# Attention 1: where the maxima's items stand among the scores and the values of a step

## What was changed

Two edits. In `PLAN` of groups 2 to 7 the transpose `n` of chunk 0 stands two items later, behind the first two `f` items. And `parts` no longer cuts a step's items into thirds: two (three from seven items on; a `z` comes on top) stand behind the first two scores, two (three from eight on) behind the last two, and only what is left between values and last two scores.

```diff
         for gg in range(2, NG0):
             t0 = 12 * (gg - 1)
             plan([("q", gg, 0), ("q", gg, 1)], (t0 - 2, t0 - 1), (1, 1))
-            plan(diagonal(gg, 0) + [("n", gg, 0)] + full(gg) + diagonal(gg, 1) + [("n", gg, 1)],
+            plan(diagonal(gg, 0) + full(gg)[:2] + [("n", gg, 0)] + full(gg)[2:] + diagonal(gg, 1) + [("n", gg, 1)],
                  range(t0 + 3, t0 + 15), (4, 4, 3, 3, 3, 3, 4, 4, 5, 5, 1, 1))
...
             if len(x) == 1 and x[0][0] == "n":
                 return [], [], x
-            k = (len(x) + 2) // 3
-            return x[:k], x[k:2 * k], x[2 * k:]
+            z = 1 if x and x[0][0] == "z" else 0
+            m = len(x) - z
+            k = z + (2 if m < 7 else 3)
+            j = len(x) - min(2 if m < 8 else 3, max(0, len(x) - k))
+            return x[:k], x[k:j], x[j:]
```

## The computation

```python
x = x + _L0_attn_a_ref(_layernorm(x, axis=-1), Wq, Wkv_down, Wk_up, Wv_up, Wout)
...
q_blhd = jnp.einsum('bld,dhk->blhk', x_bld, Wq)
latent_bll = jnp.einsum('bld,dc->blc', x_bld, Wkv_down)
k_blhd = jnp.einsum('blc,chk->blhk', latent_bll, Wk_up)
v_blhd = jnp.einsum('blc,chk->blhk', latent_bll, Wv_up)
attn = jnp.einsum('bqhd,bkhd->bhqk', q_blhd, k_blhd) / jnp.sqrt(HD)
attn = jax.nn.softmax(jnp.where(mask, attn, neg_inf), axis=-1)
y_blhd = jnp.einsum('bhqk,bkhd->bqhd', attn, v_blhd)
return jnp.einsum('bqhd,hdo->bqo', y_blhd, Wout)
```

## The kernel as it stood

| | before |
|---|---|
| time, median of 3 runs | 2025.33 us (2019.01 to 2029.76) |
| the profiled execution | 2027.12 us |
| its span | 2025.3 us |
| TensorE busy in the span | 1784.8 us (88%) |
| VectorE busy | 1596.5 us (79%) |
| ScalarE busy | 1192.3 us (59%) |
| GpSimd busy | 955.7 us (47%) |
| granted TensorE clock, mean | 0.951 |

### Profiler output for the unedited kernel

One profiled execution on the slowest core, in us unless ns is written; L12 is line 12 of the kernel. 1 busy time (PEld: TensorE's weight loads), 2 busy tenths in 40 slices (PEclk: granted clock), 3 DMA queues, 4 the chain that ended last, 5 costly groups with the idle time before them and its releaser, 6 DMA issues.

```text
span 2025.3 us, 33172 instructions
## 1 busy us (share of the span) xinstructions
PE 1784.8 (88%) x12499; PEld 1215.2 (60%) x12499; DVE 1596.5 (79%) x2099; ACT 1192.3 (59%) x2056; POOL 955.7 (47%) x386
## 2 busy tenths in 40 slices
PE   6899999887798987799999888889887777899999
PEld 5444454446455656677887555555555555678887
DVE  4566656528698988678876899999999999887777
ACT  2355444533697843446655667767777766655554
POOL 3266655612197951010000288878889889600000
PEclk9799999989799988799999999999999999999999
DMA  3111112000122220101100000000001000111000
GB/s 89 33 33 33 33 33 50 16 12 1 45 84 94 94 68 1 35 28 37 32 16 1 1 2 2 1 1 2 2 1 33 1 2 1 33 32 32 17 16 22
DMA packets 39555, 53.98 MB, mean 27 GB/s; under 512 B 6179, under 2 KB 22790, under 8 KB 39398
## 3 DMA queue, kind: packets, MB, share of 16 engines
q1 hardware_dynamic: 38870, 50.82, 9.0%
q10 hardware_dynamic: 528, 1.05, 0.2%
HBM read 37.83 MB, written 1.18 MB: 19 GB/s over the span
## 4 chain that ended last, share of the span: by engine, by line
PE 54%; issue 18%; DVE 18%; POOL 5%; ACT 3%; DMA 1%; SPq 0%; DVEq 0%; ACTq 0%; POOLq 0%; PEldq 0%
PE ps L46 10%; PE ps L47 9%; PE ps L48 9%; DVE negm L2724 7%; PE ps L1697 3%; PE ps L532 3%; PE ps L548 3%; PE ps L581 2%; PE ps L573 2%; DVE AF L2731 2%; PE ps L1685 2%; PE ps L2636 1%; POOL AR_plain L2529 1%; PE ps L2553 1%; DVE AF L825 1%
## 5 line engine op out<-in xcount | busy, mean ns | idle before, releaser
L2724 DVE TENSOR_REDUCE negm<-ps 128x64 bf16<-128x1024 f32 x256 | 301.8, 1213 | 20.1 <-PE ps L2627 20.0
L2529 POOL TENSOR_TENSOR AR_plain<-AF 128x2048 f32<-128x2048 f32 x64 | 261.7, 4094 | 31.5 <-ACT AF L2680 31.3
L46 PE MATMUL ps<-XH,AR 128*128 128x512 f32 x616 | 255.9, 415 | 23.4 <-DVE XL L251 5.9
L2688 ACT ACTIVATE AF<-ps 128x1024 f32<-128x1024 f32 x192 | 196.4, 1023 | 133.1 <-PE ps L2636 131.8
L755 POOL TENSOR_TENSOR AF<-AF 128x2048 f32<-128x2048 f32 (+3 forms) x52 | 184.7, 3551 | 179.1 <-ACT AF L695 176.2
L47 PE MATMUL ps<-XL,AR 128*128 128x512 f32 x616 | 245.5, 399 | 0.0
L48 PE MATMUL ps<-XH,AR 128*128 128x512 f32 x616 | 245.4, 398 | 0.0
L695 ACT ACTIVATE AF<-ps 128x512 f32<-128x512 f32 (+1 forms) x304 | 154.0, 576 | 147.4 <-PE ps L532 69.0
L2636 PE MATMUL ps<-negm,ident_bf 128*128 128x512 bf16 x512 | 161.3, 398 | 81.0 <-DVE negm L2724 80.6
L2731 DVE TENSOR_REDUCE AF<-AF 128x128 f32<-128x2048 f32 x96 | 218.4, 2275 | 0.0
L285 POOL TENSOR_SCALAR var_eps<-mv 128x8 f32<-128x8 f32 x10 | 4.2, 420 | 355.3 <-DVE mv L262 355.2
(11 more groups left out here) (329 smaller groups left out, 4199.2 us busy)
## 6 DMA issues: line engine op xcount, KB each, us to landing
AF<-scan_c_rows SPq DMA_DIRECT2D x32, 512.0 KB, 3.7
AR<-AR SPq DMA_DIRECT2D x96, 128.0 KB, 2.4
AF<-in_L_ffn_Wg_dram SPq DMA_DIRECT2D x21, 256.0 KB, 2.7
AF<-in_L_ffn_Wu_dram SPq DMA_DIRECT2D x21, 256.0 KB, 3.1
AF<-in_L_ffn_Wd_dram SPq DMA_DIRECT2D x21, 256.0 KB, 3.8
AF<-in_L_attn_a_Wq_dram SPq DMA_DIRECT2D x1, 512.0 KB, 4.0
AF<-in_L_attn_a_Wout_dram SPq DMA_DIRECT2D x1, 512.0 KB, 8.9
lnt<-in_L_ffn_W_fc_dram SPq DMA_DIRECT2D x2, 256.0 KB, 6.9
```

The lines of the kernel that those rows point to most:

```text
L46: pe.matmul(out, ah, bh, start=start, stop=False)
L2529: pool.tensor_tensor(p6[m % 3].rearrange("p (j q i) -> p j q i", j=HJ, i=2), e6[m % 4].rearrange("p (j q i) -> p j q i", j=HJ, i=2), w6i[: ...
L2688: act.activation(o[:, :, q0:q0 + 2 * SUB], bank(2 * (j % 3), 2).rearrange("p (j c) -> p j c", j=HJ), ACT.Exp).then_inc(s6_e, 1)
L2724: dve.tensor_reduce(negm6[:, j % 4, :], bank(2 * (j % 3), 2).rearrange("p (j q i) -> p q j i", j=HJ, i=2), mybir.AxisListType.XY, ALU.max, ...
```

## Measured

Change in run time: -0.43%.

The changed kernel takes 2018.5 us (median of 10 runs, 2011.35 to 2020.66) against 2025.82 us for the kernel before on the same chip (10 runs): ratio 0.9957, 95% interval 0.9943 to 0.9971, so 0.43% or 8.7 us faster (the interval is 5.9 to 11.5 us; the two medians by themselves are 7.3 us apart). The profiled execution took 2012.71 us, its span is 2010.9 us.

The account below looks back on a forecast made before the run. TensorE was taken to bound attention 1, so only its waits could be won back: 5.4 + 5 = 10.4 us at most, taken as 8 us after some return as waits of items. Forecast 2017 us, range 2007 to 2027.

Parts of the forecast that it names:

- What bounds the stage: Attention 1, roughly 60 to 460 us: TensorE bounds it, busy 114.58 and 111.63 of 120 us; only its waits can be won back.
- some 4 us: TensorE's waits in each group's 44 us of attention 1, together with bubbles that the busy time hides.
- The transpose's wait: Transpose of the first chunk's maxima (L587), groups 2 to 7: starts 0.9 us late behind VectorE; moving it gains 5.4 us.
- Four scores in a row: Seams of four-item steps: four scores over three banks, the last waiting for an exponential; splitting them gains about 5 us.
- A give-back of 2.4 us: Step seams: some gain returns as waits of items, pairs about 1.0 us apart where VectorE takes about 1.4 us for two.

## Review

### Why the prediction held, and which of its terms were mis-sized

**The main cause.** The kernel is 8.7 us faster (ratio 0.9957, interval 0.9943 to 0.9971) because TensorE, which bounds attention 1, no longer stands at two places. One is the transpose of the finished maxima of chunk 0, which stood first behind them and waited for VectorE; moved two items later, alone, it gave 0.6 us in a group and 2.84 us from step 17 to 84 of the stage's 96 steps, a stretch of 252.77 us in the kernel before. The other is four scores in a row over three PSUM banks at the seam of a four-item step, where the fourth started 0.44 us late; split two and two, alone, they gave 0.6 us in a group and 3.14 and 2.58 us from step 17 to 84 in two profiles. Both together gave 6.15 us, and the whole change 7.22 us. In the group before these steps the four-item steps gave 1.4 us more (steps 5 to 17 took 46.83 us with the transpose alone, 45.40 us with the four-item steps alone and 45.44 us with the whole change). 7.22 + 1.4 = 8.6 us. That it meets the measured 8.7 us so closely is partly luck: the interval is 5.9 to 11.5 us.

**What bounds the stage: right.** The prediction took TensorE as the limit, so that only its waits could be won back. No matmul was added or removed, and 6.23 of the 7.22 us came as idle time of TensorE, from 12.69 to 6.46 us in steps 17 to 84. With the four-item steps alone most of the gain sat inside the busy time instead (2.35 of 3.14 us), the bubbles that the prediction had named and not priced. Its "some 4 us" of waits in a group rest on no row: the idle time was 13.8 us in 240 us, 2.5 us in a group, and the change took 1.2 us off one (44.38 to 43.18 us).

**The transpose's wait, put at 0.9 us in each of six groups, 5.4 us: right in kind, too large.** Alone, the move gave 0.6 us where a group ran undisturbed, 2.84 us from step 17 to 84 (3.3 us, an estimate, if one wait for a DMA had been as long as before). The transpose's idle time was about 0.62 us, and in five groups only; in group 5, where items of the output projection stand among the others, the trace before shows none. The prediction took the whole distance, 0.9 us, by which the transpose started late. But the transpose and the values behind it had started almost at once (0.01 us apart) when the wait ended; in the kernel with the move alone, the item that takes the place starts 0.34 us behind the score, and the values another 0.32 us. A stretch that is free of waiting still has these edges.

**Four scores in a row, put at 5 us: about right, by a measure that does not hold.** The split at the four-item steps gave 3.14 and 2.58 us in steps 17 to 84 and about 1.4 us in the group before, 4.0 to 4.5 us. The 5 us had been taken as a fifth of the weight loads' waits for ScalarE, and that was no measure: with the whole change these waits went up from 17.6 to 29.4 us at the scores while the kernel got faster. The fourth score's late start of 0.44 us (0.22 us of it idle), and a stretch of 4.13 us that became 3.68 us, say it directly. One of the two waits that the prediction read, at 230.83 us, is at the seam of the step with `z` and three items; the four-item steps alone left it, and the scores' idle time for ScalarE from 60 to 460 us was 5.4 us before, 3.7 us with them and 0.6 us with the whole change.

**A give-back of 2.4 us, from two pairs of items close together on three banks: hardly there.** With the four-item steps alone, where such pairs first appear, steps 4 to 10 of a group took 21.4 us instead of 21.95 us and no item waited. With the whole change the items' idle time for VectorE, all lines of items from 60 to 460 us, was 2.4 us instead of 1.8 us. That the total came out right, 8 us forecast, owes something to luck: the transpose's term was 2.1 to 2.5 us too large and the give-back about 1.8 us too large, against each other, and 1.1 us came from places that the prediction had not priced (next point).

**What the prediction did not see: the parts depend on each other.** With the items' new places but the transpose still first behind its maxima, TensorE's idle time before it rose from 0.63 to 1.28 us, because only two scores instead of four now separated them, and steps 17 to 84 gained 0.78 us only (about 2 us without one stretch at a low clock). With the new places for three-item steps alone it even took 2.84 us more (about 2 us without the longer wait for a DMA): an item now stood between the waiting transpose and the values, which started 0.75 us behind the transpose instead of 0.01 us. With the transpose out of the way, the places of three-item and `z` steps turn into a gain, the 7.22 - 6.15 = 1.1 us that the whole change has over transpose and four-item steps together. What shortens a three-item step (3.45 to 3.22 us from values to values) no run shows. What makes the transpose late is VectorE's order, as the trace has it and no run tested: the `z` item (the sum of the exponentials) ahead of the last three maxima waits 3.00 us for ScalarE's reciprocal, and without it they could have been ready about 1.2 us earlier, an estimate.

**What stays open.** The timed ratios of the partial kernels are better than their stretches explain: the four-item steps alone measured 0.9951 (about 10 us, interval 0.9936 to 0.9966), and their stretches account for 4.0 to 4.5 us, 0.998; transpose and four-item steps together measured 0.9943 where their stretches say about 0.996. From the stage's end on (the first transposes of the next stage's weights), where all kernels have the same code (seven further stages), the eight profiles took 1573.8 to 1583.7 us, so differences of this size come and go there; what steers them was not tried. So the stretches show where attention 1 got faster, and the timed 8.7 us agree with them, but it is not shown that nothing outside the stage has a part in it. Nor can it be said whether the whole change is better than transpose and four-item steps together: the timed ratios, 0.9957 and 0.9943, have intervals that overlap, and the stretches favour the whole change by 1.1 us. The profiled pair, at 14.4 us, also overstates the gain: in the profile of the kernel before one score waited 1.30 us for a DMA at 133.53 us, which the same instructions did not show in the kernel with only the transpose moved, and its projection at the stage's end ran at a lower clock. Steps 2 to 5 went the other way, 14.57 us before and 15.86 us after: the granted clock from 85 to 90 us was 0.78 and 0.56.

### What to carry to other kernels

An instruction on the bounding engine that needs the last result of a list worked off by another engine should stand a few independent pieces of work behind that result, and the distance has to be counted in the new order: spreading the fillers differently can bring producer and consumer nearer and eat the gain. Work that uses one ring of banks should be dealt out evenly across a step's seam as well, not only inside the step: here four in a row on three banks made the fourth 0.44 us late. Price a wait by the idle time on the matmuls' own row and by the time between two fixed points of the schedule, not by the weight loads' waits.

### What the runs showed of the hardware that was not expected

The Trainium skill (TensorE: Matmul & The Clock Gate, Part 2) says that weight loads may be pulled ahead of matmuls in flight while matmuls stay in program order. The trace agrees: the waits of PEld grew from 17.6 to 29.4 us at the scores, while the matmuls' idle time for ScalarE at the same line fell from 5.4 us to 0.6 us. That weight loads reach their wait earlier fits this; no run isolates it. The waits of PE have both, before and then after, 60 to 460 us:

```profile
PE ps L532 <- ACT AF L695: 5.4, 23, 0.3
```

```profile
PE ps L535 <- ACT AF L698: 0.6, 3, 0.2
```

An item's matmul costs about 0.24 us in the middle of TensorE's stream and up to 0.7 us right behind a wait: with the new places for three-item steps alone, where one item stands between the waiting transpose and the values, the two started 0.75 us apart instead of 0.01 us, and the same matmuls from step 4 to 10 of a group took 0.3 us more than before.

The granted clock falls for short stretches in some profiles and not in others, at the same instructions. The projection's last 32 matmuls, before and after:

```profile
438.49 5.44 PE L612 MATMUL ps<-AF 128*128 128x128 f32 x32 [1.99 <-POOL AF L744]
```

```profile
427.82 3.81 PE L615 MATMUL ps<-AF 128*128 128x128 f32 x32 [1.99 <-POOL AF L747]
```

They took 5.44 and 5.43 us in two of the eight profiles and 3.81 us in the other six. In the 10 us around them (435 to 445 us before, 425 to 435 us after) the mean granted clock was 0.83 before and 1.00 after, of the levels 1.2 and 2.4 GHz, though TensorE had waited the same 1.99 us for GpSimd ahead of them. That is 1.6 us which the order of the items does not explain.
